# A gather of expert rows that also waits for the first layer of an earlier tile

## The edit

`gather(t)` waits, from tile 4 on, also until h_full is t - 3. Every `step` raises h_full by one when the first layer of its tile is complete, so this is the first layer of tile t - 4, the (t - 3)rd tile of the order.

```diff
                 if t >= SLOTS:
                     pool.wait_ge(tp_free, t - SLOTS + 1)
                     pool.wait_ge(gated, t - SLOTS + 1)
+                if t > SLOTS:
+                    pool.wait_ge(h_full, t - SLOTS)
                 known = B if t >= FULL else OLD
                 pool.indirect_dma_start(got[s], None, rows[0:known * L],
                                         bass.IndirectOffsetOnAxis(src_row[:, t:t + 1], 0),
```

## The program it belongs to

```python
logits = silu(t @ rw1 + rb1) @ rw2 + rb2          # t: 2048 x 256, after a layernorm
vals, idx = top_k(logits, 2)
w = softmax(masked, axis=1)                       # the logits outside the top two are -inf
eh = silu(einsum('td,edh->teh', t, ew1) + eb1)    # first layer, 256 -> 512
eo = einsum('teh,ehd->ted', eh, ew2) + eb2        # second layer, 512 -> 256
y  = t + einsum('te,ted->td', w, eo)
```

## Baseline

| | |
|---|---|
| time, median of 3 | 552.47 us (551.99 to 552.91) |
| the profiled execution | 551.08 us, its span 549.3 us |
| PE (TensorE) busy | 482.6 us, 88% |
| DVE (VectorE) busy | 361.4 us, 66% |
| ACT (ScalarE) busy | 277.2 us, 50% |
| POOL (GpSimd) busy | 172.3 us, 31% |
| mean granted TensorE clock | 0.968 of full speed |
| first to last gather (L459) | issued from 354.2 to 516.6 us |
| indirect DMA instructions on POOL | 39 gathers of 1090 ns, 39 scatters of 1053 ns (means) |

### Its profile

One profiled execution on the slowest core, in us unless ns is written; L12 is line 12 of the kernel. 1 busy time (PEld: TensorE's weight loads), 2 busy tenths in 40 slices (PEclk: granted clock), 3 DMA queues, 4 the chain that ended last, 5 costly groups with the idle time before them and its releaser, 6 DMA issues.

```text
span 549.3 us, 11913 instructions
## 1 busy us (share of the span) xinstructions
PE 482.6 (88%) x3812; PEld 337.4 (61%) x3812; DVE 361.4 (66%) x863; ACT 277.2 (50%) x717; POOL 172.3 (31%) x184
## 2 busy tenths in 40 slices
PE   6999889999989999989999998788888978777790
PEld 2455479655569755569755567667656655555560
DVE  5733876777777786777685869956676543434357
ACT  5364565266465265456345548327554554545450
POOL 1310242212043132134040113332555544445431
PEclk9999999999999999999999999889998989898996
DMA  8801000324300315300213154711321451122735
GB/s 336 303 0 40 1 1 1 116 80 152 116 0 0 115 38 191 116 0 0 76 39 115 54 194 168 307 39 53 100 61 59 118 205 61 41 65 57 215 118 212
DMA packets 20123, 54.40 MB, mean 99 GB/s; under 512 B 3333, under 2 KB 9742, under 8 KB 19056
## 3 DMA queue, kind: packets, MB, share of 16 engines
q1 hardware_dynamic: 16048, 43.32, 22.0%
q0 software_dynamic: 3744, 9.47, 6.0%
q10 hardware_dynamic: 288, 1.05, 0.5%
HBM read 36.98 MB, written 17.76 MB: 100 GB/s over the span
## 4 chain that ended last, share of the span: by engine, by line
PE 42%; issue 19%; DVE 12%; another core or an unknown queue 10%; ACT 9%; POOL 4%; ACTq 2%; DMA 1%; DVEq 1%; POOLq 0%; SPq 0%
PE pj L1405 11%; PE op L1636 8%; PE pj L1615 4%; ACT up_f L694 4%; PE sc L1595 2%; ACT up_f L502 2%; PE pj L1716 2%; ACT up_f L700 2%; POOL pn L441 1%; PE sc L1492 1%; POOL rstd L411 1%; PE op L1716 1%; DVE stats L730 1%; PE tpB L1578 1%
## 5 line engine op out<-in xcount | busy, mean ns | idle before, releaser
L1405 PE MATMUL pj<-up,up_f 128*128 128x512 f16 x480 | 110.2, 382 | 5.6 <-ACT down L533 2.7
L1405 PEld LDWEIGHTS pj<-up,up_f 128*128 128x128 f16 x480 | 45.6, 99 | 63.7 <-ACT down L533 6.5
L645 ACT ACTIVATE p<-sc,nm 128x128 f32<-128x128 f32 x128 | 45.2, 369 | 45.0 <-DVE nm L1246 45.0
L441 POOL TENSOR_TENSOR pn<-p,inv 128x256 f32<-128x256 f32 x64 | 40.9, 660 | 85.9 <-DVE inv L1212 85.9
L459 POOL DMA_INDIRECT cst<-rows,src_row x39 | 42.5, 1090 | 73.4 <-DVE up_f L1180 54.4
L1716 PE MATMUL pj<-up_f,up 128*128 128x128 f16 x624 | 53.7, 221 | 3.5 <-issue 3.4
L694 ACT ACTIVATE up_f<-pj,halved 128x128 f32<-128x128 f32 x104 | 29.7, 370 | 49.3 <-remote 35.8
L1716 PEld LDWEIGHTS pj<-up_f,up 128*128 x624 | 43.1, 99 | 16.9 <-issue 6.5
L472 POOL DMA_INDIRECT picked<-wch,dst_row x39 | 41.1, 1053 | 22.5 <-DVE up_f L1180 9.8
L1636 PE MATMUL op<-wch,outs 128*128 128x256 f16 x256 | 45.1, 282 | 2.4 <-DVE outs L1275 2.4
L411 POOL TENSOR_TENSOR rstd<-veps,nhalf 128x4 f32<-128x4 f32 (+1 forms) x13 | 12.7, 974 | 106.3 <-DVE veps L738 105.9
(11 more groups left out here) (264 smaller groups left out, 1022.4 us busy)
## 6 DMA issues: line engine op xcount, KB each, us to landing
raws<-in_staged SPq DMA_DIRECT2D x12, 512.0 KB, 5.3
split<-halved SPq DMA_DIRECT2D x12, 512.0 KB, 2.9
down<-split SPq DMA_DIRECT2D x4, 1024.0 KB, 8.4
rows<-row SPq DMA_DIRECT2D x4, 528.0 KB, 3.0
small<-in_x SPq DMA_DIRECT2D x4, 512.0 KB, 3.4
up<-in_ctx SPq DMA_DIRECT2D x4, 512.0 KB, 4.7
v<-in_w SPq DMA_DIRECT2D x2, 1024.0 KB, 9.1
resid<-outs SPq DMA_DIRECT2D x4, 512.0 KB
```

What stands on the lines that cost most here:

```text
L441: pool.tensor_tensor(pn2[:, n % 2, k], p2[:, n % 2, k], inv2[:, n % 2, k].unsqueeze(2).to_broadcast([P, 2, P]), ALU.mult)\
L645: last = act.activation(p2[:, s, i, :], sc[s][:, i * P:(i + 1) * P], ACT.Exp, bias=nm2[:, s, i:i + 1], scale=1.0, accum_out=sum2[:, s, i:i ...
L1405: last = pe.matmul(out, w(c), v(c), start=(i == 0), stop=(i == len(terms) - 1))
```

## Forecast, written ahead of the run

TensorE was taken to bound the expert part, with idle gaps: 1.8 of 2.15 us regained per two tiles, at twelve waits, saves about 21 us from 552.5, giving 531 us; 8 times in 10 between 521 and 553.

## On the chip

Change in run time: -3.9%.

| | before | after |
|---|---|---|
| time, median (8 runs each) | 552.46 us (551.28 to 553.74) | 530.82 us (529.93 to 532.32) |
| ratio, 95% interval | | 0.9613 (0.9597 to 0.9629) |
| span of the profiled execution | 549.3 us | 530.4 us |
| PE busy | 482.6 us, 88% | 476.3 us, 90% |
| ACT busy | 277.2 us, 50% | 278.9 us, 53% |

The account below looks back on a forecast made before the run.

Parts of the forecast that it names:

- the matmul rows said "no effect": Before the gather: by these rows the new wait is met at 470.92 us, before the gather at 471.38, and does nothing.
- the late silu: ScalarE's silu starts at 474.52 us, its layer ended at 470.92; read as TensorE's signals held up during back-to-back indirect DMAs.
- the other reading: At the gather's new wait: GpSimd sees TensorE's signal at once and the time stays at 552.5 us; chance 0.22.
- the signals come through soon after the first scatter: On GpSimd, chain breaks there: signal 0.5 to 0.8 us after 471.08, silu near 471.8 us instead of 474.52.
- The sum: Expert part: 1.8 us of TensorE's idle time kept per two tiles, twelve such waits, so about 21 us saved.
- The term: TensorE's idle time in two tiles: 9.00 - 6.85 = 2.15 us, of which 1.8 us comes back.
- the gather's delay is free: The gather goes out later, but its rows aren't needed before the tile after next, so it costs nothing.
- the strongest way to the other side: Later gathers and scatters land behind transposes needing them: 0.2 us for 35 tiles, about 559 us; slower had chance 0.16.

## Afterwards

### Why the prediction was right

**The main cause.** While GpSimd issues indirect DMAs one right behind the other, the semaphore updates of TensorE are held up: a first layer done at 470.92 us was signalled at 474.40, when four DMAs in a row had been issued. Until then ScalarE had no tile to work on, and TensorE soon none of ScalarE's copies of transposed tiles: of 2.15 us of idleness in two tiles it stood some 1.3 us for such a copy. The change makes a gather wait for one of the very signals that are held up. So the run stops there, the signal comes out, and of 12 hold-ups of that signal by over 2 us none is left. A pause of 0.63 us on GpSimd before each gather, with no wait on TensorE at all, brought the same gain (528.67 us against 550.68 beside it), and the same wait for the tile before, met on arrival, brought none (550.5 us).

**That the matmul rows said "no effect".** By the rows of the matmuls the new wait was met before the gather could start. The prediction took the late silu as the truer sign of when the signal arrives, and gave 0.22 to the other reading. This was the step that mattered, and it held: after the change, at a layer that ended at 455.04 us, the silu (456.84), VectorE's weighing (456.86) and the gather (457.56) all started long after the matmul.

**That the signals come through soon after the first scatter.** The prediction had them 0.5 to 0.8 us after the scatter's end. After the change it is 0.13 us at the tile near 455 us, with the silu at 0.25, but the scatter takes 1.35 us there instead of 1.19, so the silu of such a tile still starts 1.8 us after its layer. The hold-ups were shortened, not removed: those of the first layer's signal add up to 26.2 us, from 40.6, and six signals of transposes are still held for over 2 us.

**The sum.** The prediction let not the idle time of ScalarE come back (4.56 us each time) but that of TensorE in a pattern of two tiles that the trace repeats, 1.8 of 2.15 us, times 12: 21 us, and 21.6 came. The term held: over eighteen tiles in the middle of the expert part a silu came every 4.52 us before and every 3.58 to 3.69 us after (by the tile where one starts to count), so two tiles got 1.7 to 1.9 us shorter. That the total came out within 0.6 us is in part luck: the sum had no term for gathers that land late, for which TensorE waits 4.9 us, and the two profiled executions differ by 18.9 us and not by 21.6. In their expert part 13.7 us of TensorE's idle time came back and 5.3 us of its busy time, since the clock was granted at its upper level more often. The clock isn't a cause of its own: before the change two tiles took 9 us with 6.85 us of matmuls at the upper level, and 9 us with 7.71 us of them at a granted clock of 0.81; and the kernel in which the gather waited for the tile before had the upper level through its whole expert part and was as slow. The hold-ups set the pace there, not the matmuls.

**That the gather's delay is free.** Not quite: TensorE now waits three times for a gather that lands late, 4.9 us in all. That is the strongest way to the other side that the prediction named; it is there, at a quarter of the gain.

**What stays open.** With gathers and scatters bounded to one row, so that 0.99 of 9.47 MB are moved, the hold-ups remain (12 over 2 us) and the kernel takes 545.63 us; and held signals came out while the last scatter's packets were under way. So it is the issue on GpSimd. Which part of the issue stops TensorE's updates, and why those of DMA engines, ScalarE and VectorE pass in the same time, no run here shows. Nor is it shown why TensorE itself stood for 0.45 and 0.40 us in such a time with nothing in the profile to end it, or whether the layer's result, too, was late in PSUM: nobody reads it before the signal.

### What to carry to other kernels

When a consumer starts late and the profile sees no engine behind it, set the end of the producer's work beside the update of its semaphore: the work may be done by its record and the signal late. If another engine issues indirect DMAs back to back in that time, break the run up with a short pause, or with a wait on the very signal that is late; here the later gathers kept TensorE waiting for 4.9 us, at a gain of 21.6. Idle time comes back only as far as the engine that sets the pace was idle, so count on that engine's gaps, not on the longest wait in the chain.

### What the hardware showed that was not expected

- TensorE's semaphore updates were held for up to 3.6 us while GpSimd issued indirect DMAs; in the same time updates by DMA engines arrived, and ScalarE's and VectorE's came within 0.013 us.
- Held updates come out together, 0.05 and 0.06 us apart (474.40, 474.45 and 474.51).
- How many bytes the DMAs move hardly matters: 3.5 us a hold-up in the median with 9.47 MB, 3.0 with 0.99 MB.
- A gap of about 0.8 us between indirect DMAs, filled by a multiply on the same engine, is enough to let the updates out. One of 0.56 us was not: before the change GpSimd stood from 434.71 to 435.27 us between a scatter and a gather, and a first layer done at 434.79 was signalled only at 438.30.
- The scatter instruction itself got longer where the run was broken, 1181 ns instead of 1053 in the mean; why, no run shows.
